# Patch embedding by row pairs: three products per pair of patch rows in place of four

**Profiler page.** One profiled execution on the slowest core, in us unless ns is written; L12 is line 12 of the kernel. 1 busy time (PEld: TensorE's weight loads), 2 busy tenths in 40 slices (PEclk: granted clock), 3 DMA queues, 4 the chain that ended last, 5 costly groups with the idle time before them and its releaser, 6 DMA issues.

```text
span 532.2 us, 7857 instructions
## 1 busy us (share of the span) xinstructions
PE 461.4 (87%) x3036; PEld 354.0 (67%) x3036; DVE 285.1 (54%) x762; ACT 215.2 (40%) x356; POOL 161.1 (30%) x183
## 2 busy tenths in 40 slices
PE   8799989999999999999999998998686765647881
PEld 8689869979979979979979987853122221212371
DVE  1674795795795796786786787552010110102164
ACT  2474484584684584684583673331000000000000
POOL 5384532532432432432431330033303033030300
PEclk9899999999999999999999998999778889788998
DMA  6890200200200200200000377549999999999648
GB/s 207 291 388 2 89 0 1 88 2 1 87 2 2 87 1 1 87 2 1 1 1 1 118 299 295 179 176 401 410 408 404 420 399 419 402 405 401 241 143 259
DMA packets 23184, 94.75 MB, mean 178 GB/s; under 512 B 4207, under 2 KB 8112, under 8 KB 18154
## 3 DMA queue, kind: packets, MB, share of 16 engines
q1 hardware_dynamic: 19314, 90.47, 43.9%
q10 hardware_dynamic: 1784, 3.36, 2.0%
q0 software_dynamic: 2048, 0.41, 0.4%
HBM read 88.56 MB, written 5.27 MB: 176 GB/s over the span
## 4 chain that ended last, share of the span: by engine, by line
PE 56%; DMA 23%; DVE 11%; ACT 4%; SPq 4%; issue 1%; ACTq 0%; POOL 0%; DVEq 0%; POOLq 0%
DMA STAGE<-in_ew 20%; PE PS L501 16%; PE PS L539 10%; PE PS L552 9%; PE PS L787 3%; DVE CV L1131 3%; PE PS L813 3%; SPq L274 2%; DMA XN<-in_cls 2%; PE PS L617 2%; PE PS L592 2%; PE PS L843 2%; DVE XN L1166 2%; DVE H L1439 1%; PE PS L514 1%
## 5 line engine op out<-in xcount | busy, mean ns | idle before, releaser
L501 PE MATMUL PS<-Wt,XD 128*122 128x192 f32 x528 | 90.9, 328 | 0.0
L501 PEld LDWEIGHTS PS<-Wt,XD 128*122 128x122 f32 x528 | 85.0, 185 | 5.6 <-issue 4.9
L1131 DVE SCALAR_TENSOR_TENSOR CV<-PS,CHAN,CV 128x857 f32<-128x857 f32 (+2 forms) x72 | 79.8, 1108 | 5.5 <-ACT CV L900 3.5
L451 POOL TENSOR_TENSOR AG<-AG,CV 128x732 f32<-128x732 f32 x23 | 48.9, 2125 | 97.4 <-ACT CV L911 97.4
L787 PE MATMUL PS<-STAGE,XPD 128*32 128x384 f32 x384 | 55.0, 607 | 23.5 <-DMA STAGE<-in_ew 23.5
L1349 DVE COPY HS<-PS 128x384 f32<-128x384 f32 x8 | 4.5, 557 | 117.5 <-PE PS L787 117.5
L813 PE MATMUL PS<-STAGE,HG 128*32 128x384 f32 x384 | 51.9, 547 | 16.9 <-DMA STAGE<-in_ew 16.2
L306 POOL DMA_DIRECT2D YB<-YS x56 | 29.9, 543 | 113.6 <-ACT YS L1060 93.6
L552 PE MATMUL PS<-Wf,AG 128*122 128x192 f32 (+1 forms) x336 | 60.6, 333 | 1.4 <-DVE AG L1174 1.4
L552 PEld LDWEIGHTS PS<-Wf,AG 128*122 128x122 f32 (+1 forms) x336 | 55.0, 189 | 1.7 <-DVE AG L1174 1.5
L787 PEld LDWEIGHTS PS<-STAGE,XPD 128*32 128x32 f32 x384 | 16.2, 132 | 58.1 <-DMA STAGE<-in_ew 33.9
(11 more groups left out here) (146 smaller groups left out, 780.2 us busy)
## 6 DMA issues: line engine op xcount, KB each, us to landing
STAGE<-in_ew SPq DMA_DIRECT2D x63, 1152.0 KB, 21.3
X<-in_xp SPq DMA_DIRECT2D x7, 1134.0 KB, 5.1
out<-H SPq DMA_DIRECT2D x4, 504.0 KB
out<-H ACTq DMA_DIRECT2D x4, 504.0 KB
STAGE<-in_ew SPq DMA_DIRECT2D x2, 576.0 KB, 18.8
YB<-YS POOLq DMA_DIRECT2D x56, 6.0 KB, 5.2
X<-in_xp SPq DMA_DIRECT2D x1, 753.5 KB, 6.8
H<-in_txt SPq DMA_DIRECT2D x1, 672.0 KB, 4.8
```

The costliest lines, as they stand in the source:

```text
L451: nc.gpsimd.tensor_tensor(img, img, tiles_of(CV[:, c, :]), ALU.mult).then_inc(ag_ready, 1)
L501: mm = nc.tensor.matmul(bank(E_BANK[q])[0:ROWS, k * D:(k + 1) * D], XD[:, c, j, a:a + ROWS], Wt[:, c, r, :], start=(c + r == 0), stop=(c + ...
L1131: nc.vector.scalar_tensor_tensor(out=cv[:, d:SEQ], in0=wide(U_BANK[c])[:, 0:SEQ - d], scalar=CHAN[:, c, k:k + 1], in1=cv[:, d:SEQ], op0=AL ...
```

**Timings so far.**

- time, median of 3 runs: 538.22 us (536.28 to 538.29)
- profiled execution: its own time, its span: 534.04 us, 532.2 us
- TensorE busy (matmuls): 461.4 us, 87%
- VectorE busy: 285.1 us, 54%
- ScalarE busy: 215.2 us, 40%
- GpSimd busy: 161.1 us, 30%
- mean granted TensorE clock: 0.953 of full speed

**Reference program.**

```python
def reference(x, txt, ...):                      # x: 8 x 3 x 224 x 224, txt: 8 x 128 x 192
    # 16 x 16 patches at stride 8: 27 x 27 = 729 tokens of 768 values
    patches = lax.conv_general_dilated_patches(x, filter_shape=(16, 16), window_strides=(8, 8), padding='VALID', ...)
    tok = jnp.einsum('bnp,dp->bnd', patches, w) + b                  # d = 192
    h = jnp.concatenate([cls, tok], axis=1) + pos_embedding          # 730 tokens
    h = jnp.concatenate([h, txt], axis=1)                            # 858 tokens
    # mixer
    u = layernorm(h)
    a = u @ W1 + b1                                                  # 192 -> 384
    g = silu(u @ W2 + b2)
    a = silu(depthwise causal convolution of a along the tokens, 4 taps, + conv_b)
    h = h + ((a * g) @ Wf + bf)                                      # 384 -> 192
    # soft mixture of 64 experts, one slot each
    xn = l2norm(layernorm(h))
    logits = xn @ (scale * l2norm(phi))
    xs = einsum('bmd,bmn->bnd', xn, softmax(logits over tokens))
    ys = gelu(xs @ w1[n] + b1[n]) @ w2[n] + b2[n]                    # 192 -> 768 -> 192 for each expert n
    return h + einsum('bnd,bmn->bmd', ys, softmax(logits over experts))
```

**Change tried.** Two patch rows that overlap share one block row. With the shared block row m, the block row above it u and the one below it l, and the filter's halves W0 (upper) and W1 (lower), the two tokens are u W0 + m W1 and m W0 + l W1. The new kernel computes m (W0 + W1) once, and (u - m) W0 and (l - m) W1: three products. `WS` holds W0 + W1. GpSimd's `x_order` writes the two differences for each channel, ScalarE's copies the shared block row. Patch rows are grouped in 14 pairs, columns in thirds, so a tile has 14 x 9 = 126 rows; the first pair has one real row. `keep_embed` has two additions where it had one: the shared product plus position, then the difference product. `M_BANK` names the PSUM banks of the shared product; two of them are also banks of `mixer_out`, which now waits for `keep_embed`. Passes that re-order tokens (`gate`, `gate_silu`, `keep_high`, `keep_low`) go in two halves, one for each row of the pair. For the first image VectorE forms the differences of two channels.

```diff
 NTXT = 128
 SEQ = NIMG + NTXT
 BLOCKS = (GRID + 1) * GRID
-WIDE = 3 * BLOCKS + 6
-SPAN = 127
+ROWPAIRS = 14
+THIRD = GRID // 3
 CH = 3
 TILES = 7
 RUN = 6
-ROWS = 122
+ROWS = ROWPAIRS * THIRD
+LEAD = GRID - 1
+COLS = LEAD + SEQ
 TOK = TILES * P
...
+        WS = here("WS", [P, CH, D])
         PB = here("PB", [P, RUN, D])
         XN = here("XN", [P, TILES, 2 * P])
         free_from(SLOT_AFTER_EMBED)
 
-        XH2 = here("XH2", [P, 2, SEQ], F32R)
-        XL2 = here("XL2", [P, 2, SEQ], F32R)
+        XH2 = here("XH2", [P, 2, COLS], F32R)
+        XL2 = here("XL2", [P, 2, COLS], F32R)
         w0_at = at[0]
         W0 = here("W0", [P, 2 * HID])
...
+        FIRST_BANK = ((2, 3, 5), (0, 1, 6))
         T_BANK1 = (2, 3, 4, 2)
         O_BANK = (0, 1, 5, 3)
         T_BANK2 = [(7, 6, 7, 6)] * (B - 1) + [(2, 4, 0, 1)]
...
@@ -256,19 +266,55 @@
 
             return s // 2
 
-        def spread(tile, q, rows):
-
-            return tile[:, :, 0:RUN * rows].rearrange("k s (p t) -> k s p t", t=RUN)[:, :, :, 2 * q:2 * q + 2]
-
-        def tiles_of(x):
-
-            return x[:, 0:RUN * ROWS].rearrange("k (p t) -> k t p", t=RUN)
+        def held(t):
+
+            return FIRST_COLUMN[t // 2] + 3 * (t % 2) if t < RUN else RUN
+
+        def two(x, q):
+
+            return x[:, FIRST_COLUMN[q]:FIRST_COLUMN[q] + 4:3, :] if q < 3 else x[:, RUN:TILES, :]
+
+        def spread(tile, q, r):
+
+            return tile[:, :, 0:2 * GRID * ROWPAIRS].rearrange("k s (a r b j) -> k s r a b j", a=ROWPAIRS, r=2, b=THIRD)[:, :, r, :, :, FIRST_COLUMN[q]]
+
+        def tiles_of(x, r):
+
+            return x.rearrange("k (a r b j) -> k r j a b", a=ROWPAIRS, r=2, b=THIRD)[:, r, :, :, :]
+
+        def in_tiles(x, r):
+            return x[:, 0:RUN * ROWS].rearrange("k (r j a b) -> k r j a b", r=2, j=3, a=ROWPAIRS)[:, r, :, :, :]
+
+        def conv_tiles(c, r):
+
+            return tiles_of(CVX[:, c * SEQ:c * SEQ + 2 * GRID * ROWPAIRS], r)
 
         def tile_cols(t):
             return slice(t * ROWS, (t + 1) * ROWS) if t < RUN else slice(RUN * ROWS, RUN * ROWS + NTXT)
 
-        def turned_pair(q, rows):
-            return bank(T_BANK1[q]).rearrange("k (s t p) -> k s p t", s=2, t=2)[:, :, 0:rows, :]
+        def grid_rows(x, r):
+
+            return x.rearrange("(i b j) d -> i b (j d)", i=GRID, j=3)[1 - r:GRID:2, :, :]
+
+        def block_rows(c):
+
+            v = X[:, c * BLOCKS:(c + 1) * BLOCKS].rearrange("p (a r b j) -> p r j a b", a=ROWPAIRS, r=2, b=THIRD)
+            return v[:, 0, :, :, :], v[:, 1, :, :, :]
+
+        def pairs_of(x):
+            return x.rearrange("p j (a b) -> p j a b", a=ROWPAIRS)
+
+        def upper_less(c):
+
+            mid, low = block_rows(c)
+            return pairs_of(XD[:, c, 0, :, :])[:, :, 1:ROWPAIRS, :], low[:, :, 0:ROWPAIRS - 1, :], mid[:, :, 1:ROWPAIRS, :]
+
+        def lower_less(c):
+            mid, low = block_rows(c)
+            return pairs_of(XD[:, c, 1, :, :]), low, mid
+
+        def turned(q, r):
+            return bank(T_BANK1[q]).rearrange("k (s t p) -> k s t p", s=2, t=2)[:, :, r, 0:ROWS].rearrange("k s (a b) -> k s a b", a=ROWPAIRS)
 
...
             n = LAST.index((b, RUN - 2, 2)) + 1
             eng.wait_ge(o_ready, n)
-            eng.dma_start(out[b, 0:112 * RUN, :].rearrange("(p t) d -> p t d", t=RUN), H[0:112, b, 0:RUN, :]).then_inc(stored, 16)
-            eng.dma_start(out[b, 112 * RUN:121 * RUN, :].rearrange("(p t) d -> p t d", t=RUN), H[112:121, b, 0:RUN, :]).then_inc(stored, 16)
-            eng.dma_start(out[b:b + 1, 121 * RUN:NIMG, :], H[121:122, b, 0:4, :]).then_inc(stored, 16)
+            for r in range(2):
+                eng.dma_start(grid_rows(out[b, 1:NIMG, :], r), H[THIRD * (1 - r):ROWS, b, 3 * r:3 * r + 3, :].rearrange("p j d -> p (j d)")).then_inc(stored, 16)
+            eng.dma_start(out[b:b + 1, 0:1, :], H[THIRD - 1:THIRD, b, 2:3, :]).then_inc(stored, 16)
             eng.wait_ge(o_ready, LAST.index((b, RUN, 1)) + 1)
             eng.dma_start(out[b, NIMG:SEQ, :], H[:, b, RUN, :]).then_inc(stored, 16)
...
@@ -322,7 +368,11 @@
         EARLY, LATE = slice(0, 4), slice(4, TILES)
 
         N_CONST = 5 * 16
-        N_POS = 6 * 16
+        N_POS = 7 * 16
+
+        N_XD = 3 * CH
+
+        N_AG = 3
         N_W = 6 * 16
         FIRST = 4
 
...
                 nc.gpsimd.memset(eps, EPS_LN).then_inc(eps_ready, 1)
+
+                def subtract(c, done):
+                    for d, low, mid in (upper_less(c), lower_less(c)):
+                        nc.gpsimd.tensor_tensor(d, low, mid, ALU.subtract).then_inc(done, 1)
...
                 pool.wait_ge(id_ready, 2)
                 nc.gpsimd.memset(H[96:P, 0, 0:RUN, :], 0.0).then_inc(zeroed, 1)
                 pool.wait_ge(zeroed, 1)
+
+                nc.gpsimd.memset(XD[:, :, 0, :, 0:THIRD], 0.0).then_inc(xd_zero, 1)
+                nc.gpsimd.memset(PB[0:THIRD, 0:2, :], 0.0).then_inc(pb_zero, 1)
+                nc.gpsimd.memset(PB[0:THIRD - 1, 2, :], 0.0).then_inc(pb_zero, 1)
+                nc.gpsimd.memset(CVX[:, 0:LEAD], 0.0).then_inc(cv_zero, 1)
+                pool.wait_ge(xd_zero, 1)
+                pool.wait_ge(pb_zero, 2)
+                pool.wait_ge(cv_zero, 1)
                 pool.wait_ge(in_x0[1], 16)
-                nc.gpsimd.tensor_copy(XD[:, 2, :, :], X[:, 2 * BLOCKS:2 * BLOCKS + RUN * SPAN].rearrange("p (i j) -> p j i", j=RUN)).then_inc(xd0[2], 1)
-                pool.wait_ge(xd0[2], 1)
+                subtract(2, xd0[2])
+                pool.wait_ge(xd0[2], 3)
                 nc.gpsimd.memset(H[96:P, 1:B, 0:RUN, :], 0.0).then_inc(zeroed, 1)
                 pool.wait_ge(zeroed, 2)
...
                 def gate(b, c):
                     pool.wait_ge(c_silu, b * CT + c + 1)
                     pool.wait_ge(g_silu, b * CT + c + 1)
-                    img = AG[:, c, 0:RUN * ROWS].rearrange("k (t p) -> k t p", t=RUN)
-                    nc.gpsimd.tensor_tensor(img, img, tiles_of(CV[:, c, :]), ALU.mult).then_inc(ag_ready, 1)
+                    for r in range(2):
+                        img = in_tiles(AG[:, c, :], r)
+                        nc.gpsimd.tensor_tensor(img, img, conv_tiles(c, r), ALU.mult).then_inc(ag_ready, 1)
                     txt_ = AG[:, c, tile_cols(RUN)]
                     nc.gpsimd.tensor_tensor(txt_, txt_, CV[:, c, NIMG:SEQ], ALU.mult).then_inc(ag_ready, 1)
...
 
                     pool.wait_ge(in_x, b * 16)
                     wait(pool, emb_done, b * 3)
-                    for c in range(1, CH):
-                        src = X[:, c * BLOCKS:c * BLOCKS + RUN * SPAN].rearrange("p (i j) -> p j i", j=RUN)
-                        nc.gpsimd.tensor_copy(XD[:, c, :, :], src).then_inc(xd_ready, 1)
-
-                pool.wait_ge(mask_ready, 4)
+                    for c in range(CH):
+                        subtract(c, xd_ready)
+
+                pool.wait_ge(mask_ready, 5)
...
-                def embed(b, q, ks=(0, 1)):
-
-                    if q < 2:
+                def embed_part(o, c, q, k):
+
+
+                    w = Wt[:, c, k, :] if k < 2 else WS[:, c, :]
+                    return nc.tensor.matmul(o, XD[:, c, k, FIRST_COLUMN[q], :], w, start=(c == 0), stop=(c == CH - 1))
+
+                def embed(b, q, ks=(0, 1, 2)):
+                    if q == 0 and ks[0] == 0:
                         wait(pe, conv_done, (b - 1) * CT + 2)
-                    else:
+                        wait(pe, xd_ready, b * N_XD)
+                    if q == 2:
                         wait(pe, g_silu, b * CT)
                     for k in ks:
-                        t = 2 * q + k
+                        if k == 2 and q == 0:
+                            wait(pe, g_silu, b * CT)
+                        if k == 2 and q > 0:
+                            wait(pe, conv_done, b * CT)
+                        if k == 2 and b == 0:
+                            pe.wait_ge(emb_used, 2)
+                        o = bank(E_BANK[q])[0:ROWS, k * D:(k + 1) * D] if k < 2 else bank(M_BANK[q])[0:ROWS, 0:D]
                         for c in range(CH):
-                            if t + c == 0:
-                                wait(pe, xd_ready, b * CH)
-                            for r in range(2):
-                                a, j = divmod(r * GRID + t, RUN)
-                                mm = nc.tensor.matmul(bank(E_BANK[q])[0:ROWS, k * D:(k + 1) * D], XD[:, c, j, a:a + ROWS], Wt[:, c, r, :],
-                                                      start=(c + r == 0), stop=(c + r == CH))
-                    if ks[-1] == 1:
+                            mm = embed_part(o, c, q, k)
+                    if ks[-1] == 2:
                         mm.then_inc(emb_done, 1)
 
...
                 def mixer_out(b, q):
                     if q == 0:
-                        pe.wait_ge(ag_ready, (b + 1) * CT * 2)
+                        pe.wait_ge(ag_ready, (b + 1) * CT * N_AG)
+                        if b + 1 < B:
```

(120 more changed lines are left out.)

39 lines of the change are left out of this document (19 added, 20 removed).

**Effect.** Slower: a run takes 2.5% more time than it did.

The changed kernel took 549.76 us (median of 4 runs, 546.92 to 550.24) against 537.25 us for the kernel before: a ratio of 1.025, 95% interval 1.022 to 1.028. The profiled execution has a span of 548.0 us where it was 532.2, 15.8 us more.

What follows compares the result with a forecast made beforehand. TensorE was taken to set the pace. Six images at 0.7 us and the first at about 2.5 gain 6.5 to 7 us; some 2 us of costs leave 4.5 to 5: 533.5 us, between 525 and 541.5.

Steps and rivals of the forecast that it cites:

- six differences take 6.6 us, just under what the doubling allows: On GpSimd, two copies of 3.14 us become six differences, estimated at 6.6 us from the gate's 2.1 us for 732 elements.
- The prediction's other side: On GpSimd, strided differences of 1.5 us each, 9 us per image, hold back the doubling: about 543 us; chance of slower 0.22.
- Most of the saved products does not arrive, because VectorE's additions double: After the embedding: of 3.1 us per image saved, only about 1 us of slack before the transposes shortens an image.
- Halved gating and copying passes take back some 0.3 us: On ScalarE, gating and copying passes cut in halves cost some 0.3 us of the gain.
- The second image, with no routing work beside its embedding: The first of the seven images whose embedding is made during the image before: about 2.5 us gained.
- More work before the first mixer and smaller store packets, some 2 us: At the start, more VectorE work before the first mixer, and smaller store packets: together a cost of some 2 us.

**Why the prediction was wrong.**

A gain of 4.5 to 5 us was forecast; the change lost about 12.5 us. The main cause: the six differences that GpSimd forms for each image take 8.1 us and stand ahead of the doubling of the normalised tiles, so the transposes start late and TensorE, which had been full, waits. With half of the differences left out and nothing else moved, the kernel took 537.9 us, as the kernel before did (ratio 1.002, 0.998 to 1.005), in place of 549.8. In that run the normalisation began 15.82 us after the start of the embedding, in the changed kernel 16.04; the first transpose came 1.39 us behind it in place of 2.77. So it is the doubling that was late, and not VectorE's work before it. The stores at the end are the second cause: written as before, they gave back 4.7 us. Why next to nothing was left of the saved products is a third matter: of the 3.1 us an image, 1.9 are lost again behind the transposes.

- **The step that failed: "six differences take 6.6 us, just under what the doubling allows".** That came from the gate, 2.1 us for 732 elements (for the 2,187 elements of six differences that rate gives even less, 6.3 us). They took 8.1 us. The gate reads one operand with a step and one without, the differences read both with a step of three elements. Read as runs of neighbours, the same lengths took 0.85 to 0.90 us each in place of 1.30 and 1.49, and the kernel 539.9 us. The term was 1.5 us too small in a place with no reserve: differences of 6.6 us would have ended at 221.8, just as the first two tiles were normalised; ending at 223.26 they moved the transposes. The prediction's other side, differences of 9 us an image and 543 us in all, was this mechanism. It was held less likely on an estimate whose reserve was smaller than its error. The Trainium skill, "GPSIMD Engine Reference", section 7, "Performance pitfalls for Q7 kernels", gives about 2.9 cycles an element in place of 1.9 where the step is over 8 bytes, a ratio of about 1.5; here the step is 12 bytes, and the measured ratio, 1.45 for the shorter shape and 1.74 for the longer, agrees in direction and roughly in size.

- **What the wait brought with it.** The granted clock, 1.00 between 120 and 300 us before, averaged 0.97 after the change. In the image looked at, TensorE stood still for 2.06 us at a granted clock of 1.00; from 224 to 227 us, right behind that, it was 0.50, which is 1.2 in place of 2.4 GHz, and twelve products took 3.30 us in place of 2.11. With half the differences it was 1.00 again. A pause of 2 us on TensorE thus cost more than itself in some images.

- **"Most of the saved products does not arrive, because VectorE's additions double": the outcome right, the reason only in part.** Even with the hold on GpSimd gone, in the run with half the differences, an image takes 39.50 us against 39.64: 0.14 us of the 3.1 us saved, where 0.7 was forecast. But two thirds of the saving arrive at the transposes: the first one comes 17.21 us after the start of the embedding in place of 19.28. The forecast had the normalisation begin at the same place, though its own terms (VectorE starts 1.1 us sooner and has 1.65 us more to do) add up to 0.55 us later. It came 0.6 us sooner: VectorE's pause for a routing product shrank from 1.75 to 0.52 us, which the forecast left out. Leaving out one of VectorE's two additions gave 0.69 us per image, in the order with the doubling first.

- **"Halved gating and copying passes take back some 0.3 us": too small.** From the first transposed tile to the next embedding an image takes 22.29 us with half the differences and 20.36 before, 1.9 us more. Over five images TensorE waits 2.4 us for ScalarE's gating passes and 2.3 us for VectorE's low part of the transposed tiles; before the change it waited 0.7 us for the gating passes. That is 0.8 us an image. One gating pass of 732 elements took 864 ns, two of 378 take 569 each; one pass for the low part took 662 ns, two halves take 523 each. Another 0.5 us goes because the transposes, now close behind the normalisation, have to follow its pace: the first eight took 1.37 us in place of 0.88. Where the rest goes isn't known. No run put these passes back together, so this is read from the waits and not shown by an experiment.

- **The second image, with no routing work beside its embedding: nearly right.** 2.5 us were forecast, 1.9 were gained; but the third image lost 3.8. Behind the normalisation of the second one its transposes came after 4.1 us in place of 1.4, at the end of a wait of 4.2 us, and from 60 to 64 us, behind that, the granted clock averaged 0.57.

- **"More work before the first mixer and smaller store packets, some 2 us": mis-sized, and the stores for the wrong reason.** The start cost 1.35 us. The tail, from the start of the last block of output products, grew from 12.2 to 17.4 us; putting the stores back gained 4.7 us by the medians, and in other runs with the new stores the tail was 15.5 to 16.8 us. The row length isn't the cause: with 112 partitions cut into rows of 2,304 bytes the kernel took 545.1 us, as with rows of 4,608 (545.1). With stores of 117 and 126 partitions the transfer engines were busy 0.70 of the time in place of 0.83. The Trainium skill, "DMA: Bandwidth & Descriptors", section "Why a DMA increments its semaphore by 16 and not by 1", says that a transfer is spread over the largest number of engines up to 16 that divides the slowest sizes of both sides; by that rule 13 and 14 engines here and 16 for 112 partitions. The ratio of the shares, 0.84, agrees with it (0.87 to 0.90 in the other runs with these stores); the trace doesn't name the engines, and the order of the rows in memory changed too, so it is supported and not shown.

Taken together, an estimate: 537.9 us with half the differences, less 3 to 4.7 for the stores, is 533 to 535 us, some 2 to 3 us under the kernel before. The arithmetic that was saved is worth that much at most in this form, if the differences were free to hide; that pair was not run.

**What to carry to other kernels.**

Work handed to an idle engine isn't free if that engine also has a short step on the main path: look at what comes next in its queue, and compare the estimate's error with the reserve there, not with the engine's busy share (30% here). Price an instruction from a row with the same steps on all its operands, and a pass cut in two from a row of half the length: here two halves cost 1.3 to 1.6 times the whole. When a layout changes, look at the number of partitions of each store as well as its bytes.

**What was not expected of the hardware.**

Two of VectorE's instructions of seven elements a row, all in SBUF, took 1,096 and 2,182 ns in place of 173 and 168 while GpSimd was at work, and in the image looked at each ended with GpSimd's instruction to within 0.03 us: the short instruction ended only when the long one did. Moving GpSimd's work beside them raised the period from 40.8 to 44.4 us. The Trainium skill, "GPSIMD Engine Reference", section 8, "Key points", names such contention for VectorE instructions with two SBUF inputs or in a 2-port mode. The second of the two here has two SBUF inputs and agrees; for the first, which has one, no run shows the mode.
